# Attention scores by single heads on four row groups of TensorE, and one exponential per step

### What does this kernel compute?

```python
# x: 32 x 256 x 128, 16 heads of 8
xn = layernorm(x)
q = rope(xn @ Wq.T + bq); k = rope(xn @ Wk.T + bk); v = xn @ Wv.T + bv     # split into heads
attn = softmax(einsum('bhqd,bhkd->bhqk', q, k) / sqrt(8))
vals = einsum('bhqk,bhkd->bhqd', attn, v)
ffn = fp8(xn) @ fp8(weight).T * scales + bias          # quantised by the largest value of all of xn
out = x + vals @ Wo.T + bo + ffn
```

### Which lines change?

Every score matmul contracts the 32 rows of one head, so `k_stack` needs no zeros, has one column block per quad, and is loaded by one transfer. The eight matmuls of a step (four for `ps_cols`, four for `ps_rows`) are issued in turn on four row groups. `ps_rows` holds two heads of both query halves per step, where it held four heads of one half, and the reduction's output is reordered to suit. `ps_cols` is one tile of two banks; the next step's matmuls wait for the one exponential that reads both.

```diff
-        k_stack = sbuf("k_stack", [P, UNROLL, QUADS, 2, SEQ], F16)
+        k_stack = sbuf("k_stack", [P, UNROLL, QUADS, SEQ], F16)
...
-        ps_rows = [psum(f"ps_rows{r}", [P, 4, SEQ], F32) for r in range(2)]
-        ps_cols = [psum(f"ps_cols{r}", [P, 2 * SEQ], F32) for r in range(2)]
+        ps_rows = [psum(f"ps_rows{r}", [P, 2, 2, SEQ], F32) for r in range(2)]
+        ps_cols = psum("ps_cols", [P, 2, 2 * SEQ], F32)
...
-                sp.wait_ge(stacks_cleared, 1)
-                for j in range(4):
-                    rows = slice(32 * j, 32 * j + 32)
-
-                    sp.dma_start(k_stack[rows, buf, :, j % 2, :], src[b, rows])\
-                      .then_inc(stack_loaded[buf], 16)
+                sp.dma_start(k_stack[:, buf], src[b]).then_inc(stack_loaded[buf], 16)
...
-            g.memset(k_stack[:, 2:4].bitcast(F32), 0.0).then_inc(pool_filled, 1)
...
-            def exponential(it, k, h):
+            def exponential(it, k, s):
...
                 act.wait_ge(cols_scored, done + 1)
-                nc.scalar.activation(probs[:, h % 8, :], ps_cols[h % 2][:], ACT.Exp, scale=SCALE)\
+                slot = 2 * s % 8
+                nc.scalar.activation(probs[:, slot:slot + 2, :], ps_cols[:], ACT.Exp, scale=SCALE)\
                   .then_inc(probs_ready, 1)
...
-            v.memset(k_stack[:, 0:2].bitcast(F32), 0.0).then_inc(stacks_cleared, 1)
...
-                v.tensor_reduce(maxima[:, ka % 2, u % 2, 4 * (u // 2):4 * (u // 2) + 4], ps_rows[u % 2][:],
-                                AX.X, ALU.max, negate=True).then_inc(rows_reduced, 1)
+                to = maxima[:, ka % 2, :, 2 * u:2 * u + 2].rearrange("p half j -> p j half")
+                v.tensor_reduce(to, ps_rows[u % 2][:], AX.X, ALU.max, negate=True).then_inc(rows_reduced, 1)
...
-            def score_rows(it, k, s, pair):
+            def score_rows(it, k, s, j, half):
...
-                rows = slice(64 * pair, 64 * pair + 64)
-                ins = mm(ps_rows[u % 2][:, 2 * pair:2 * pair + 2, :], q_stack[rows, buf, t, half * P:(half + 1) * P],
-                         k_stack[rows, buf, t], start=True, stop=True)
-                if pair == 0:
+                t, buf = u // 2, ka % UNROLL
+                head = 2 * (u % 2) + j
+                rows = slice(32 * head, 32 * head + 32)
+                ins = mm(ps_rows[u % 2][:, j, half, :], q_stack[rows, buf, t, half * P:(half + 1) * P],
+                         k_stack[rows, buf, t, :], start=True, stop=True)
+                if j == 1 and half == 1:
                     ins.then_inc(rows_scored, 1)
...
-                if due(count := batch(it, k) * HEADS + 2 * s + pair - 1):
+                if due(count := batch(it, k) * 8 + s):
                     pe.wait_ge(probs_ready, count)
...
-                rows = slice(64 * pair, 64 * pair + 64)
-                ins = mm(ps_cols[pair][:, kt * SEQ:(kt + 1) * SEQ], k_stack[rows, buf, t, s % 2, kt * P:(kt + 1) * P],
+                head = 2 * (s % 2) + j
+                rows = slice(32 * head, 32 * head + 32)
+                ins = mm(ps_cols[:, j, kt * SEQ:(kt + 1) * SEQ], k_stack[rows, buf, t, kt * P:(kt + 1) * P],
                          q_stack[rows, buf, t, :], start=True, stop=True)
-                if kt == 1:
+                if j == 1 and kt == 1:
                     ins.then_inc(cols_scored, 1)
...
                 await_rows(it, k, s)
-                await_cols(it, k, s, 0)
-                score_cols(it, k, s, 0, 0)
-                score_rows(it, k, s, 1)
-                score_cols(it, k, s, 0, 1)
-                await_cols(it, k, s, 1)
-                score_cols(it, k, s, 1, 0)
-                score_rows(it, k, s, 0)
-                score_cols(it, k, s, 1, 1)
+                await_cols(it, k, s)
+                for half in range(2):
+                    for j in range(2):
+                        score_cols(it, k, s, j, half)
+                        score_rows(it, k, s, j, half)
```

More of the change, by code:

```diff
@@ L222, in attention_and_ffn @@
         dve_step = sem("dve_step")
-        stacks_cleared = sem("stacks_cleared")
         weight_largest = sem("weight_largest")
@@ L297, in turned_rows @@
         def turned_rows(r, half):
-            return ps_cols[half][:] if r else ps_rows[1][:, 2 * half:2 * half + 2].rearrange("p a b -> p (a b)")
+            return ps_cols[:, half, :] if r else ps_rows[1][:, half].rearrange("p a b -> p (a b)")
         block = ctx.enter_context(nc.Block())
@@ L313, in _ @@
             sp.dma_start(bf_rows[:], bf.partition_broadcast(P)).then_inc(setup_loaded, 16)
-            sp.wait_ge(pool_filled, 5)
+            sp.wait_ge(pool_filled, 4)
             for c in range(2):
@@ L343, in store_parts @@
                 for b in range(2):
-                    if due(count := (it + (k - 4) // 4 + 1) * 80):
+                    if due(count := (it + (k - 4) // 4 + 1) * 32):
                         sp.wait_ge(stack_loaded[(k + b) % UNROLL], count)
@@ L358, in load_stacks @@
                 pair = it * 2 + k // 2
-                if due(count := (batch(it, k) - 3) * HEADS):
+                if due(count := (batch(it, k) - 3) * 8):
                     sp.wait_ge(cols_scored, count)
@@ L432, in _ @@
             g = nc.gpsimd
-            g.memset(k_stack[:, 2:4].bitcast(F32), 0.0).then_inc(pool_filled, 1)
             g.memset(v_pad[:], 0.0).then_inc(pool_filled, 1)
-            pool.wait_ge(pool_filled, 2)
+            pool.wait_ge(pool_filled, 1)
             quads = v_pad[:].rearrange("p b kt (g e j) c -> p (b kt g) e j c", e=2, j=4)
@@ L615, in _ @@
             copy_group(0)
-            def exponential(it, k, h):
+            def exponential(it, k, s):
                 if not exists(it, k):
                     return
-                done = batch(it, k) * HEADS + h
-                if h % 4 == 0:
-                    if due(count := batch(it, k) * QUADS + h // 4 - 1):
+                done = batch(it, k) * 8 + s
+                if s % 2 == 0:
+                    if due(count := batch(it, k) * QUADS + s // 2 - 1):
                         act.wait_ge(values_summed, count)
                 act.wait_ge(cols_scored, done + 1)
-                nc.scalar.activation(probs[:, h % 8, :], ps_cols[h % 2][:], ACT.Exp, scale=SCALE)\
+                slot = 2 * s % 8
+                nc.scalar.activation(probs[:, slot:slot + 2, :], ps_cols[:], ACT.Exp, scale=SCALE)\
                   .then_inc(probs_ready, 1)
@@ L657, in side_job @@
                         act.wait_ge(values_summed, count)
-                    act.wait_ge(pool_filled, 5)
+                    act.wait_ge(pool_filled, 4)
                     for b in range(2):
@@ L676, in act_batch @@
                 for s in range(8):
-                    exponential(it, k, 2 * s)
-                    exponential(it, k, 2 * s + 1)
+                    exponential(it, k, s)
                     if s == 1:
@@ L979, in await_rows @@
                 if u == 0:
-                    pe.wait_ge(stack_loaded[ka % UNROLL], (it + ka // 4 + 1) * 80)
+                    pe.wait_ge(stack_loaded[ka % UNROLL], (it + ka // 4 + 1) * 32)
                 if isinstance(it, int) and batch(it, ka) == 0 and u == 1:
@@ L993, in score_rows, with await_cols, score_cols @@
                     return
-                t, half, buf = u // 2, u % 2, ka % UNROLL
-                rows = slice(64 * pair, 64 * pair + 64)
-                ins = mm(ps_rows[u % 2][:, 2 * pair:2 * pair + 2, :], q_stack[rows, buf, t, half * P:(half + 1) * P],
-                         k_stack[rows, buf, t], start=True, stop=True)
-                if pair == 0:
+                t, buf = u // 2, ka % UNROLL
[4 more added lines that the diff above has]
+                if j == 1 and half == 1:
                     ins.then_inc(rows_scored, 1)
-            def await_cols(it, k, s, pair):
+            def await_cols(it, k, s):
                 if not exists(it, k):
                     return
-                if s % 2 == 0 and pair == 0:
+                if s % 2 == 0:
                     pe.wait_ge(shift_loaded[s // 2][k % 2], (it * 2 + k // 2 + 1) * 16)
-                if due(count := batch(it, k) * HEADS + 2 * s + pair - 1):
+                if due(count := batch(it, k) * 8 + s):
                     pe.wait_ge(probs_ready, count)
-            def score_cols(it, k, s, pair, kt):
+            def score_cols(it, k, s, j, kt):
                 if not exists(it, k):
@@ L1043, in sum_values @@
                 if kt == 0:
-                    pe.wait_ge(probs_ready, batch(it, k) * HEADS + 4 * t + 4)
+                    pe.wait_ge(probs_ready, batch(it, k) * 8 + 2 * t + 2)
                 if s == 0:
@@ L1051, in sum_values @@
                     h = 4 * t + j
-                    slot = 4 * t + 2 * (j % 2) + j // 2
                     ins = mm(ps_values[32 * j:32 * j + 32, g * SEQ:(g + 1) * SEQ], v_pad[:, buf, kt, h, :],
-                             probs[:, slot % 8, kt * SEQ:(kt + 1) * SEQ],
```

(1 more changed line is left out.)

### What did one profiled run look like?

One profiled execution on the slowest core, in us unless ns is written; L12 is line 12 of the kernel. 1 busy time (PEld: TensorE's weight loads), 2 busy tenths in 40 slices (PEclk: granted clock), 3 DMA queues, 4 the chain that ended last, 5 costly groups with the idle time before them and its releaser, 6 DMA issues.

```text
span 510.1 us, 14262 instructions
## 1 busy us (share of the span) xinstructions
PE 441.0 (86%) x4492; PEld 202.9 (40%) x4492; DVE 421.5 (83%) x690; ACT 368.3 (72%) x814; POOL 309.3 (61%) x387
## 2 busy tenths in 40 slices
PE   0544669999999999999999999999999999999994
PEld 0433323444444444443444444444444444434432
DVE  5999898898889888888989888988898989898721
ACT  2565427777788877877878787878788787787781
POOL 5375474566677767576767666766677776732223
PEclk9985758999999999999999999999999999999997
DMA  9435024231424241515142332414242424140010
GB/s 236 124 105 150 15 90 120 90 110 54 135 75 117 74 124 52 155 52 154 53 132 75 111 96 81 125 64 123 72 134 73 123 67 126 53 136 24 24 43 21
DMA packets 84073, 48.31 MB, mean 95 GB/s; under 512 B 5699, under 2 KB 81862, under 8 KB 84038
## 3 DMA queue, kind: packets, MB, share of 16 engines
q1 hardware_dynamic: 75718, 43.67, 28.3%
q10 hardware_dynamic: 8320, 4.19, 2.9%
HBM read 26.09 MB, written 17.30 MB: 85 GB/s over the span
## 4 chain that ended last, share of the span: by engine, by line
PE 62%; ACT 13%; DVE 11%; issue 7%; DMA 3%; SPq 2%; ACTq 0%; POOL 0%; POOLq 0%
PE ps_values L1053 21%; PE ps_cols L1018 14%; ACT probs L627 9%; PE ps_rows L996 8%; PE ps_side L1073 6%; DVE maxima L866 4%; PE ps_side L1114 4%; PE ps_side L1079 3%; PE ps_side L1091 3%; PE ps_side L1108 2%; ACT turned L643 2%; DVE largest L770 1%; DVE stats L717 1%; DMA bf_rows<-in_L_ffn_bias 1%; ACT v_pad L664 1%
## 5 line engine op out<-in xcount | busy, mean ns | idle before, releaser
L866 DVE TENSOR_REDUCE maxima<-ps_rows 128x4 f16<-128x1024 f32 x256 | 308.8, 1220 | 48.1 <-PE ps_rows L996 45.6
L627 ACT ACTIVATE probs<-ps_cols 128x512 f32<-128x512 f32 x512 | 280.2, 604 | 56.0 <-PE ps_cols L1018 54.1
L1018 PE MATMUL ps_cols<-q_stack,k_stack 64*128 64x256 f16 x1024 | 169.2, 274 | 20.0 <-ACT probs L627 14.9
L996 PE MATMUL ps_rows<-k_stack,q_stack 64*128 64x512 f16 x512 | 167.3, 395 | 7.1 <-DVE maxima L866 5.1
L1053 PE MATMUL ps_values<-probs,v_pad 128*32 128x256 f32 x2048 | 164.1, 392 | 1.1
L1018 PEld LDWEIGHTS ps_cols<-q_stack,k_stack 64*128 64x128 f16 x1024 | 57.3, 94 | 119.2 <-ACT probs L627 63.9
L511 POOL TENSOR_SCALAR x_magic<-x_magic 128x256 f32<-128x256 f32 x32 | 12.9, 404 | 125.4 <-DVE x_magic L917 80.8
L1053 PEld LDWEIGHTS ps_values<-probs,v_pad 128*32 128x32 f32 x2048 | 41.0, 108 | 56.9 <-issue 56.1
L996 PEld LDWEIGHTS ps_rows<-k_stack,q_stack 64*128 64x128 f16 x512 | 46.6, 93 | 13.3 <-DVE maxima L866 7.1
L474 POOL TENSOR_TENSOR turned<-turned,table 128x512 f32<-128x512 f32 x32 | 40.8, 1275 | 9.8 <-ACT turned L643 9.3
L643 ACT ACTIVATE turned<-ps_side,bias_cols 128x256 f32<-128x256 f32 x64 | 26.8, 469 | 26.9 <-PE ps_side L1073 26.9
(11 more groups left out here) (101 smaller groups left out, 448.5 us busy)
## 6 DMA issues: line engine op xcount, KB each, us to landing
q_stack<-scratch_q SPq DMA_DIRECT2D x32, 256.0 KB, 2.9
k_stack<-scratch_k SPq DMA_DIRECT2D x128, 64.0 KB, 2.4
xg<-in_L_attn_x ACTq DMA_DIRECT2D x8, 512.0 KB, 5.3
xc<-xnT SPq DMA_DIRECT2D x16, 256.0 KB, 2.4
scratch_q<-parts SPq DMA_DIRECT2D x16, 256.0 KB, 2.5
scratch_k<-parts SPq DMA_DIRECT2D x16, 256.0 KB, 2.5
x_rows<-in_L_attn_x SPq DMA_DIRECT2D x32, 128.0 KB, 2.1
out<-result SPq DMA_DIRECT2D x32, 128.0 KB, 2.0
```

Source lines behind the costliest of these rows:

```text
L627: nc.scalar.activation(probs[:, h % 8, :], ps_cols[h % 2][:], ACT.Exp, scale=SCALE)\
L866: v.tensor_reduce(maxima[:, ka % 2, u % 2, 4 * (u // 2):4 * (u // 2) + 4], ps_rows[u % 2][:], AX.X, ALU.max, negate=True).then_inc(rows_re ...
L996: ins = mm(ps_rows[u % 2][:, 2 * pair:2 * pair + 2, :], q_stack[rows, buf, t, half * P:(half + 1) * P], k_stack[rows, buf, t], start=True, ...
L1018: ins = mm(ps_cols[pair][:, kt * SEQ:(kt + 1) * SEQ], k_stack[rows, buf, t, s % 2, kt * P:(kt + 1) * P], q_stack[rows, buf, t, :], start=T ...
```

### How fast was the old version?

| what | value |
|---|---|
| median of three runs | 511.36 us (510.4 to 512.5) |
| the profiled execution | 511.97 us, span 510.1 us |
| TensorE matmuls busy | 441.0 us (86%) |
| VectorE busy | 421.5 us (83%) |
| ScalarE busy | 368.3 us (72%) |
| GpSimd busy | 309.3 us (61%) |
| chain that ended last | TensorE 62%, ScalarE 13%, VectorE 11% |
| granted TensorE clock, 200 to 420 us | 1.00 |

### What was predicted before the run?

TensorE was taken to set the pace in the steady part. Five steps gaining 0.21 us minus two losing 0.34 us saved 0.37 us per batch, times 32 is 12 us: 500 us predicted, range 482 to 528.

### Did it help?

New time over old: 1.0671, so slower.

The changed kernel takes 545.92 us (median of four runs, 543.55 to 549.52) where the kernel before took 511.48 us in the same job: a ratio of 1.0671, 95% interval 1.0643 to 1.07. It is slower by 34 us. The profiled execution, the slowest of the four, has a span of 547.6 us, 37.5 us longer than that of before.

What follows compares the result with a forecast made beforehand.

Steps and rivals of the forecast that it cites:

- four matmuls side by side save 0.21 us per step: TensorE's score matmuls: four 32-row matmuls at once need two rounds of about 0.11 us instead of four, 0.21 us less per step.
- The way in which the prediction feared a slower kernel: Weight loads or row groups keep scores near 0.5 us, loop 1.6 us, time about 530 us; chance of slower 0.32.
- the loop's length: Step without a side job: exponential 0.97 us, then 0.43 and 0.05 us, 1.45 us where 1.11 us was enough.
- extending the copies' slope: ScalarE's 1024-column exponential: 256 more columns cost a copy 188 ns, so 593 + 2 x 188 = 0.97 us.
- "about five steps of eight" gain 0.21 us, two lose 0.34 us: Steps of a batch: side jobs still end last in about five, the new loop in two; 0.37 us saved per batch.
- TensorE's side jobs: Projection, transposes or output work on TensorE, carried by most steps; expected to end last in about five of eight.
- The forecast's sum: Per batch: 5 x 0.21 - 2 x 0.34 = 0.37 us saved, times 32 is 12 us.

### Why was the prediction wrong?

**The main cause.** The forecast was 500 us, faster; the time was 545.92 us, 34 us slower. The two column banks had been written and read in turn, so that a bank's matmuls lay under the other bank's exponential; the change made them one buffer, and each step became a loop: an exponential of 1.03 us, 0.05 us to TensorE, 0.44 us of scores until the next exponential can begin, 1.52 us in all where 1.11 us had been enough. With the alternation put back, the matmuls issued bank by bank to suit, and all else of the change kept, the kernel took 508.46 us, 0.9941 of the time before. With the merged exponential alone put into the kernel before, it took 575.36 us. And where half of the row scores were left out so that the merged columns could have a second buffer, it took 475.14 us, against 563.68 us with one.

**Right: four matmuls side by side save 0.21 us per step.** Eight matmuls of 32 rows take 0.32 us to the value matmuls, the six of before 0.54 us: 0.22 us. The way in which the prediction feared a slower kernel, scores that stay near 0.5 us, did not happen, and the kernel was slower all the same.

**Nearly right: the loop's length.** The forecast was 1.45 us, measured were 1.52 us. What was off is the exponential over 1024 columns: 0.97 us by extending the copies' slope, 1.03 us in the trace. It is hardly shorter than the two of 512 columns that it replaces, which took 1.09 to 1.11 us together; merging them won 0.06 to 0.08 us and cost the overlap. The Trainium skill says in TensorEngine Tiling (Array Packing) (Performance Considerations, PSUM Bottleneck) that tiling speeds up TensorE but not the evacuation of PSUM; the trace agrees, with scores that went from 0.54 to 0.32 us and an evacuation that only went from 1.1 to 1.03 us.

**The step that failed: "about five steps of eight" gain 0.21 us, two lose 0.34 us.** The prediction counted five steps of a batch as set by TensorE's side jobs, each shorter by what the scores save, and two as set by the new loop. By step lengths at the full clock only the output step (1.86 to 1.65 us) gains all of it, and the steps that turn the values or project gain 0.18 us at most. Four to five steps lose: in an even batch those without a side job go from 1.11 to 1.52 us and from 1.36 to 1.52 us, and the step that turns the maxima from 1.20 to 1.52 us. The prediction also took a step with a side job as TensorE's alone. Where ScalarE copies that job's result before its next exponential, the loop runs through the copy: the step after the projection went from 1.85 us to 2.10 us, that with the heads' copy from 1.55 or 1.69 us to 1.71 or 1.85 us. The forecast's sum was 0.37 us saved per batch; it is 0.86 us lost in an even batch and 0.54 us in an odd one. The gain had been counted too high even without the loop: with the alternation put back a batch was only 0 to 0.12 us shorter than before, since what the output step of an even batch won (1.66 us instead of 1.86 us) was lost in the step behind it, in which TensorE waited for ScalarE's exponentials (1.55 us instead of 1.36 us).

**Not in the prediction: the clock.** TensorE waits more, and its granted clock falls: in one batch of four of the steady part (14.93 us instead of 13.88 us) and in the tail (0.65, against 0.90 over the last 27.5 us before the change). Of the 37.5 us between the two profiled spans 29.3 us lie in the 29 intervals from the third batch's copy of the maxima to the last one's; six slow batches at 1.05 us are 6.3 us of that, and 23.0 us are the loop. 6.7 us lie in the tail and 1.5 us ahead of the third copy. Matmuls that nobody reads, put into TensorE's waits at the start of each batch, held the clock at 1.00 through the steady part and brought 540.36 us. So the lowered clock comes with the waits that the loop leaves on TensorE, and I estimate its price at 6 to 11 us of the 34: 5.6 us by that run, and 6.3 us of slow batches with 4.4 us of the tail by the intervals. It can't be the main cause: the kernel with only the merged exponential ran its steady part at 1.00 and was the slowest.

**Not the cause: VectorE.** Its idle time before the reductions grew from 48.1 to 75.0 us, but with reductions of half the columns the full-clock batches stayed at 14.0 and 14.6 us.

What to buffer is also a rule of the Trainium skill: Perfetto Trace Analysis (Optimizing Tensor Performance, Matmuls) wants independent matmul groups to rotate through PSUM banks so that ScalarE or VectorE can empty one under the next group's matmuls. The runs agree: the second buffer for the merged columns took ScalarE's wait for score matmuls from 118.6 to 44.6 us.

### What carries over to other kernels?

When two instructions are merged into one over both halves of a double buffer, the buffer is single afterwards: add up the loop of producer, hand-over and consumer (here 0.44 + 0.05 + 1.03 us) and compare it with the length of every step, including those where the consumer has a copy to do first. A faster producer helps such a loop only by its own share (29 us here, by a loop that is 0.24 us shorter), and a merged instruction must win more than the overlap that it takes away. If the merge is wanted, find the banks for a second buffer first.

### What did the runs show of the hardware that had not been expected?

- Less work made a kernel slower through the clock: with half of the row scores left out and one buffer, 563.68 us (one run) at a mean granted clock of 0.871, against 549.52 us at 0.915 in the profiled execution with all of them.
- Matmuls whose result nobody reads, of an operand of zeros, put into waits that were idle, kept the clock at 1.00 and shortened the kernel (540.36 us against 545.92 us). In the slow batches eight value matmuls took 1.01 us instead of 0.57 us; the granted clock of such a stretch was 0.50, the lower of the two levels, 1.2 GHz. Before that fall TensorE had waited 1.14 and 0.64 us for exponentials at two successive steps:

```profile
275.65 0.26 PE L1012 MATMUL ps_cols<-q_stack,k_stack 32*128 32x256 f16 x1 [1.14 <-ACT probs L621]
...
277.25 0.27 PE L1012 MATMUL ps_cols<-q_stack,k_stack 32*128 32x256 f16 x1 [0.64 <-ACT probs L621]
...
277.65:281.00 3.35, 3.35 (x28) 0.99 (x28) 2.32 (x2) 3.00 (x4) 3.04 (x3) 0.50 0.52 145
```

The first two are lines of the changed kernel's timeline for TensorE, ahead of such a slow stretch, and the third is the stretch behind them, in the form of the stretches above (the clock is 0.50). The waits alone don't tell when it falls: the odd batch ahead of this one began with waits of 1.13 and 0.55 us and kept its clock. The even batch two further on has the same work and kept it too, and why the fall comes in one of the two only was not found out.
